# An eight-core transformer block: PE's queue rebuilt, the first sequence scored in fp32

**Profile.** How to read it: one execution, slowest core, us unless ns; L and a number is a source line. 1 busy time by engine, 2 the same in 40 slices (tenths; PEclk the granted TensorE clock), 3 DMA queues, 4 the chain that set the end, 5 groups by cost and what they waited for, 6 DMA issues and landing times.

```text
span 89.0 us, 1830 instructions; the slowest of 8 cores (88.5 to 89.0 us)
## 1 busy us (share of the span) xinstructions
PE 79.0 (89%) x514; PEld 50.4 (57%) x514; DVE 71.2 (80%) x319; ACT 57.7 (65%) x138; POOL 45.8 (51%) x107
## 2 busy tenths in 40 slices
PE   4999999899999999999999999999999897788300
PEld 3745888666539857896455949787525342242000
DVE  4266767999935586879999989989999998999760
ACT  2335242986999999922969969705598968557200
POOL 5680005405074362158330220088799989999870
PEclk9999999999999999999999999999999999999965
DMA  0219600000000000000000000000000300001411
GB/s 26 42 20 254 186 15 0 11 0 0 0 0 0 0 0 11 0 4 0 0 0 0 11 0 0 0 0 0 0 0 7 118 0 0 4 0 62 174 59 59
DMA packets 3469, 2.37 MB, mean 27 GB/s; under 512 B 482, under 2 KB 3072, under 8 KB 3460
## 3 DMA queue, kind: packets, MB, share of 16 engines
q1 hardware_dynamic: 3450, 2.25, 8.4%
q10 hardware_dynamic: 10, 0.01, 0.0%
HBM read 1.21 MB, written 1.05 MB: 25 GB/s over the span
## 4 chain that ended last, share of the span: by engine, by line
PE 37%; DVE 29%; POOL 13%; ACT 10%; issue 6%; POOLq 1%; DVEq 0%; ACTq 0%
DVE acc L1237 11%; PE ps_o L542 9%; PE ps_s L526 5%; POOL half_sums L1609 4%; PE ps_b L364 4%; ACT th L802 3%; POOL out_sb L1625 3%; ACT y_odd L838 2%; DVE acc L1226 2%; POOL rstd L1568 2%; ACT probs L811 2%; PE ps_y L469 2%; PE ps_y L376 2%; PE ps_a L490 2%; PE ps_o L490 2%
## 5 line engine op out<-in xcount | busy, mean ns | idle before, releaser
L542 PE MATMUL ps_o<-u,probs 128*128 128x129 f32 x128 | 15.9, 277 | 0.2 <-ACT probs L811 0.2
L542 PEld LDWEIGHTS ps_o<-u,probs 128*128 128x128 f32 x128 | 15.1, 192 | 1.2 <-ACT probs L811 0.7
L838 ACT ACTIVATE y_odd<-ps_y,combine_y 128x128 f32<-128x128 f32 x40 | 11.5, 374 | 5.4 <-PE ps_y L607 4.2
L1237 DVE SCALAR_TENSOR_TENSOR acc<-ps_y,combine_y,acc 128x128 f32<-128x128 f32 x40 | 13.8, 345 | 0.6
L802 ACT ACTIVATE th<-ps_s,unscale 128x512 f32<-128x512 f32 x16 | 10.4, 690 | 2.2 <-PE ps_s L526 2.1
L1609 POOL TENSOR_TENSOR half_sums<-y_odd 128x512 f32<-128x512 f32 (+1 forms) x9 | 10.4, 1153 | 0.2 <-ACT y_odd L838 0.2
L607 PE MATMUL ps_y<-expert_hi,h2T_hi 128*128 128x512 f16 x20 | 7.6, 378 | 1.1 <-DVE acc L1237 0.8
L1237 DVE SCALAR_TENSOR_TENSOR acc<-ps_s,combine_y,acc 128x128 f32<-128x128 f32 x24 | 8.3, 345 | 0.2
L811 ACT ACTIVATE probs<-th 128x1024 f32<-128x1024 f32 x8 | 8.2, 1053 | 0.1
L1561 POOL TENSOR_TENSOR rstd<-var,minus_half 128x4 f32<-128x4 f32 x4 | 4.1, 1017 | 6.9 <-DVE var L1081 6.7
L607 PE MATMUL ps_y<-expert_hi,h2T_lo 128*128 128x512 f16 x20 | 7.6, 379 | 0.0
(11 more groups left out here) (254 smaller groups left out, 185.7 us busy)
## 6 DMA issues: line engine op xcount, KB each, us to landing
out_dram<-out_sb SPq DMA_DIRECT2D x3, 256.0 KB, 2.3
expert_w<-in_L_ffn_expert_w_dram SPq DMA_DIRECT2D x1, 512.0 KB, 5.9
beta_w<-in_L_ffn_beta_w_dram SPq DMA_DIRECT2D x1, 512.0 KB, 7.0
out_dram<-out_sb SPq DMA_DIRECT2D x2, 128.0 KB, 1.7
attn_w<-n_attention_weights_dram SPq DMA_DIRECT2D x1, 64.0 KB, 2.7
emb<-in_L_tok_emb_weight_dram SPq DMA_DIRECT2D x1, 56.0 KB
conv<-n_L_tok_conv_weight_dram ACTq DMA_DIRECT2D x1, 1.0 KB
emb<-in_L_tok_emb_weight_dram SPq DMA_DIRECT2D x1, 6.5 KB
```

The costliest lines, as they stand in the source:

```text
L542: last = nc.tensor.matmul(o, probs[b % 2][:, t, s * P:(s + 1) * P], u1[b][:, t, 0:D + 1], start=(t == 0), stop=(t == J - 1))
L838: last = nc.scalar.activation(y_odd[i // 2 % 4][:, i % 2, n, :], y, ACT.Copy, scale=combine_y[b][:, j, HE + n:HE + n + 1])
L1237: nc.vector.scalar_tensor_tensor(acc[b][:, j, :], y_slot(b, j)[0][0][:, e * D:(e + 1) * D], combine_y[b][:, j, e:e + 1], acc[b][:, j, :], ...
```

**Starting point.**

- median of 3 runs: 91.48 us (91.43 to 92.09)
- profiled execution, its own time: 90.77 us
- span in the profile, slowest core: 89.0 us (cores: 88.5 to 89.0)
- PE busy: 79.0 us (89%), 514 instructions
- VectorE (DVE) busy: 71.2 us (80%), 319 instructions
- ScalarE (ACT) busy: 57.7 us (65%), 138 instructions
- GpSimd (POOL) busy: 45.8 us (51%), 107 instructions
- chain that ended last: PE 37%, DVE 29%, POOL 13%, ACT 10%, issue 6%

**Computes.**

```python
h = tok(x)                        # embedding (max-abs fake-quantized), 2-tap depthwise conv (fake-quantized), relu
h = h + attn(layernorm(h))        # proj = u @ W; scores = tanh(proj @ u.T); softmax(scores) @ u
h = h + ffn(layernorm(h))
# ffn: logits = x @ gate_w + mean(ins @ rmod_w); softmax; top 2 of 8 experts
#      gam = mean(ins @ gamma_w.T);  bet = einsum('nh,ehd->ed', ins, beta_w) / 16
#      out = sum over the chosen e of p_e * (gam_e * (x @ expert_w_e + expert_b_e) + bet_e)
```

**Change tried.** Sequence 0 is projected and scored with fp32 matmuls; its hi and lo halves and their splits are gone, and ScalarE copies the fp32 transposes out instead. `bias_products`, `spread_bias_max` and `centre_experts(0)` move ahead on PE and write other PSUM banks, the quantization steps are found in two parts, the tokens' rows sit in a cleared 128-row tile, several matmuls with an identity become transposes, and the calls of all four queues are reordered. The core of the diff:

```diff
-        y_row = sb("y_row", [B, S], fp16)
+        y_row = sb("y_row", [P, S], fp16)
+        uT_first = sb("uT_first", [P, S], fp32)
+        pT_first = sb("pT_first", [P, S], fp32)
...
+            def project_first():
+                pe.wait_ge(loaded["attn"], 16)
+                pe.wait_ge(utlo_done[0], 1)
+                nc.tensor.matmul(ps_a[:, :], attn_w[:, :], uT_first[:, :], start=True, stop=True).then_inc(p_mm, 1)
+
+            def scores_first(t):
...
+                nc.tensor.matmul(ps_s[t % 2][:, :], uT_first[:, t * P:(t + 1) * P], pT_first[:, :],
+                                 start=True, stop=True).then_inc(s_mm, 1)
...
             def bias_products():
-                pe.wait_ge(expert_hi_done, 2)
+                pe.wait_ge(h_relu, 6)
...
-            keep_warm(ps_b, 6)
+            keep_warm(ps_b, 7)
             turn_conv()
-            keep_warm(ps_b, 2)
+            keep_warm(ps_b, 3)
             spread_conv_max()
-            spread_emb_max()
+            keep_warm(ps_b, 1)
             spread_rows(0)
-            keep_warm(ps_b, 4)
-            spread_taps()
             spread_rows(1)
             keep_warm(ps_b, 1)
-            spread_attn_max()
+            spread_emb_max()
+            keep_warm(ps_b, 2)
+            spread_taps()
+            keep_warm(ps_b, 2)
             spread_rows(2)
             embed(0)
+            spread_rows(3)
             embed(1)
-            spread_rows(3)
-            keep_warm(ps_b, 8)
+            spread_attn_max()
+            keep_warm(ps_b, 2)
+            instruction_means()
+            mean_products()
             embed(2)
+            embed(3)
             turn_u1(0)
-            embed(3)
-            instruction_means()
-            project(0)
-            mean_products()
+            bias_products()
+            project_first()
+            centre_experts(0)
+            turn_u1(1)
+            scores_first(0)
+            scores_first(1)
+            spread_bias_max()
             spread_weight_max()
-            scores(0, 0)
-            scores(0, 1)
-            turn_u1(1)
+            project(1)
+            scores_first(2)
+            scores_first(3)
             centre_gate()
-            scores(0, 2)
-            scores(0, 3)
-            centre_experts(0)
-            centre_experts(1)
-            project(1)
+            scores(1, 0)
+            turn_u1(2)
+            scores(1, 1)
             attend(0, 0)
...
             turn_h2(0, 0)
             turn_h2(0, 1)
...
             gate(0)
-            bias_products()
             attend(1, 0)
-            spread_bias_max()
...
+            def u1_out_first():
+                act.wait_ge(t_mm, 1)
+                nc.scalar.activation(uT_first[:, :], ps_a[:, :], ACT.Copy).then_inc(utlo_done[0], 1)
+
+            def p_out_first():
+                act.wait_ge(p_mm, 1)
+                nc.scalar.activation(pT_first[:, :], ps_a[:, :], ACT.Copy).then_inc(plo_done[0], 1)
...
             relu(0)
             relu(1)
+            means_copy()
             relu(2)
+            relu(3)
+            u1_out_first()
+            norm_1(1)
             attn_out()
-            u1_hi(0)
-            norm_1(1)
-            means_copy()
-            p_hi(0)
-            relu(3)
+            p_out_first()
+            norm_1(2)
+            u1_hi(1)
             tanh(0, 0)
             tanh(0, 1)
-            u1_hi(1)
             exp(0, 0)
+            p_hi(1)
             tanh(0, 2)
             tanh(0, 3)
             exp(0, 1)
-            p_hi(1)
-            experts_hi(0)
-            norm_1(2)
-            experts_hi(1)
+            norm_1(3)
             u1_hi(2)
...
+            make_table()
+            one_hot(2)
+            make_h_scale()
             measure_attn()
-            make_table()
-            scale_attn()
-            one_hot(2)
+            measure_gate()
+            one_hot(3)
             stats_1(0)
...
             norm_1_on_vector(0)
-            one_hot(3)
+            stats_1(2)
             shift_1(1)
-            split_attn()
-            u1_lo(0)
-            measure_experts()
-            stats_1(2)
-            p_lo(0)
             aggregate_1(2)
             take_means()
```

More of the change, by code:

```diff
@@ L276, in tower_kernel @@
         uthi_done = sem("uthi_done")
-        utlo_done = sem("utlo_done")
+        utlo_done = [sem(f"utlo_done{b}") for b in range(B)]
         p_mm = sem("p_mm")
         phi_done = sem("phi_done")
-        plo_done = sem("plo_done")
+        plo_done = [sem(f"plo_done{b}") for b in range(B)]
         s_mm = sem("s_mm")
@@ L383, in turn_conv @@
                 for k in range(2):
-                    last = nc.tensor.matmul(ps_y[1][:, k:k + 1], conv[:, k:2 * D:2], one[:, :], start=True, stop=True)
+                    last = nc.tensor.transpose(ps_o[0][:, k:k + 1], conv[:, k:2 * D:2], one[:, :])
                 last.then_inc(conv_mm, 1)
@@ L389, in spread_conv_max @@
                 pe.wait_ge(conv_max_found, 1)
-                nc.tensor.matmul(ps_s[0][:, 0:P], conv_max[:, :].to_broadcast([P, P]), ident[:, :],
-                                 start=True, stop=True).then_inc(conv_max_mm, 1)
+                nc.tensor.transpose(ps_s[0][:, 0:P], conv_max[:, :].to_broadcast([P, P]), ident[:, :])\
+                  .then_inc(conv_max_mm, 1)
             def spread_emb_max():
                 pe.wait_ge(emb_max_found, 1)
-                nc.tensor.matmul(ps_o[1][:, 0:V], emb_max[0:V, :].to_broadcast([V, P]), ident[0:V, 0:V],
-                                 start=True, stop=True).then_inc(emb_max_mm, 1)
+                nc.tensor.transpose(ps_o[1][:, 0:V], emb_max[0:V, :].to_broadcast([V, P]), ident[0:V, 0:V])\
+                  .then_inc(emb_max_mm, 1)
             def spread_taps():
@@ L410, in spread_attn_max @@
                 pe.wait_ge(attn_max_found, 1)
-                nc.tensor.matmul(ps_s[0][:, 0:P], weight_max[:, 0:1].to_broadcast([P, P]), ident[:, :],
-                                 start=True, stop=True).then_inc(attn_max_mm, 1)
+                nc.tensor.transpose(ps_s[0][:, 0:P], weight_max[:, 0:1].to_broadcast([P, P]), ident[:, :])\
+                  .then_inc(attn_max_mm, 1)
             def spread_weight_max():
-                pe.wait_ge(means_out, 2)
+                pe.wait_ge(h_relu, 4)
                 pe.wait_ge(weight_max_found, 2)
                 for n in range(2):
-                    last = nc.tensor.matmul(ps_y[0][:, n * P:(n + 1) * P],
-                                            weight_max[:, n + 1:n + 2].to_broadcast([P, P]), ident[:, :],
-                                            start=True, stop=True)
+                    last = nc.tensor.transpose(ps_o[0][:, n * P:(n + 1) * P],
+                                               weight_max[:, n + 1:n + 2].to_broadcast([P, P]), ident[:, :])
                 last.then_inc(weight_max_mm, 1)
@@ L444, in centre_gate @@
                 pe.wait_ge(centre_made, 1)
-                pe.wait_ge(gam_ready, 1)
-                nc.tensor.matmul(ps_y[1][:, 0:E], centre[:, :], gate_w[:, :], start=True, stop=True)\
+                pe.wait_ge(scales_ready, 1)
+                nc.tensor.matmul(ps_o[0][:, 2 * P:2 * P + E], centre[:, :], gate_w[:, :], start=True, stop=True)\
                   .then_inc(gate_mm, 1)
             def centre_experts(half):
-                pe.wait_ge(loaded["expert"], 16)
-                pe.wait_ge(centre_made, 1)
                 if half:
-                    pe.wait_ge(gate_ready, 1)
+                    pe.wait_ge(gam_ready, 1)
                 else:
-                    pe.wait_ge(scales_ready, 1)
+                    pe.wait_ge(loaded["expert"], 16)
+                    pe.wait_ge(centre_made, 1)
+                    pe.wait_ge(means_out, 2)
                 es = slice(half * HE, (half + 1) * HE)
@@ L466, in bias_products @@
                 pe.wait_ge(loaded["bias"], 16)
-                pe.wait_ge(expert_hi_done, 2)
+                pe.wait_ge(h_relu, 6)
                 for e in range(E):
-                    nc.tensor.matmul(ps_y[0][:, 0:D], mean_of[:, e * P:(e + 1) * P], beta_w[:, e, :], start=(e == 0), stop=False)
+                    nc.tensor.matmul(ps_o[1][:, 0:D], mean_of[:, e * P:(e + 1) * P], beta_w[:, e, :], start=(e == 0), stop=False)
                 pe.wait_ge(gam_ready, 1)
-                nc.tensor.matmul(ps_y[0][:, 0:D], gam_of[:, :], expert_b[:, :], start=False, stop=True)\
+                nc.tensor.matmul(ps_o[1][:, 0:D], gam_of[:, :], expert_b[:, :], start=False, stop=True)\
                   .then_inc(bias_mm, 1)
@@ L475, in spread_bias_max @@
                 pe.wait_ge(bias_max_found, 1)
-                nc.tensor.matmul(ps_y[0][:, 0:P], bias_max[:, :].to_broadcast([P, P]), ident[:, :],
-                                 start=True, stop=True).then_inc(bias_max_mm, 1)
+                nc.tensor.transpose(ps_o[1][:, D:D + P], bias_max[:, :].to_broadcast([P, P]), ident[:, :])\
+                  .then_inc(bias_max_mm, 1)
```

(245 more changed lines are left out.)

121 lines of the change are left out of this document (58 added, 63 removed).

**After the run.** Change in run time: -5.3%.

| | before | after |
|---|---|---|
| median | 91.46 us (91.19 to 92.09, 4 runs) | 87.32 us (86.15 to 87.97, 4 runs) |
| ratio, 95% interval | | 0.9468 (0.9340 to 0.9595) |
| profiled execution, its own time | 90.77 us | 86.15 us |
| span, slowest core | 89.0 us | 84.4 us |
| first scores start (slowest core) | 20.38 us | 18.39 us |

The account below looks back on a forecast made before the run. PE was taken to bound the middle, VectorE (with GpSimd busy) the end. Savings of 1.9 us on PE and 1.4 on VectorE, overlapping and partly given back to ScalarE, took 1.7 off 91.48: 89.8 us, range 88.0 to 92.0.

Parts of the forecast that it names:

- The first scores will hardly start earlier.: PE's opening: bias products and half of the expert centring (0.94 us) now precede the first scores, so their start hardly moves.
- 1.9 us less on PE's middle: Middle of PE's queue: the bias products, 1.89 us at 34.54 us on the chain of waits, move before the first projection.
- The last embedding: Opening, on the chain: 1.08 us from 16.87 us, to come ahead of the first normalization without waiting for a one-hot.
- fp32 for sequence 0: PE's opening: first projection and four scores in fp32 add 1.4 us of PE; two dropped splits save VectorE 1.4 us.
- The rival: ScalarE's added 1.64 us delays the first tanh and all after, uncaught by the tail: about 92.8 us; slower given 0.18.
- VectorE's tail: End, 65 to 75 us, VectorE busy 9.78 of 10: without two splits, 1.4 us less, it reaches its last additions earlier.

**Why the prediction was wrong.**

The direction was right and the size was not: 1.7 us were forecast, 4.1 us came, and 87.32 us lies outside the range of 88.0 to 92.0.

The main cause of the gain is the rate of TensorE in the opening. Before, an embedding group of eight matmuls took 1.04 us at 9.44 us and 0.61 us from 14.52 us on: PE ran at 1.2 GHz until 11.5 to 13.7 us, although it was busy without a gap from 5 to 10 us. After, the rate is up at 4.5 to 7.2 us. Of the 4.6 us that the span lost, the earlier rate is worth some 3.0 to 3.5 and the rest of the change 1.1, and two comparisons agree on that. With one line of the changed kernel put back, so that the token rows are spread by matmuls of 4 contraction rows instead of 128, the rate rose at 10 to 21 us and the kernel took 92.52 us, 1.0134 (1.0068 to 1.0200) of the time before: the gain was gone, and more. Its core whose rate rose at 12.5 us had a span of 87.5 us, 3.1 above the changed kernel and 1.1 under a core before whose rate rose at 12.2. In the other direction, with only PE's opening filled, the kernel before took 89.76 us, 0.9836 (0.9805 to 0.9868), and its best core had a span of 85.5 us, 3.0 to 3.5 less than the 88.5 to 89.0 before and 1.1 above the changed kernel. The Trainium skill, "TensorE: Matmul & The Clock Gate", section "Part 1: The HAM clock gate (the "warmup" mystery)", states that the array's clock starts at 1.2 GHz and that activity releases 2.4 GHz; the trace agrees on both levels, with 128 columns in 0.104 us and in 0.055 us.

Point by point:

- *"The first scores will hardly start earlier."* This is the step that failed. They start 2.0 us earlier, 18.39 against 20.38 us. The bias products and the half of the expert centring were priced at full rate, rightly, but the embeddings and row matmuls ahead of them ran at 1.2 GHz before, and the sum held no term for their getting faster. The first two embeddings alone went from 3.55 to 1.96 us on the chain of waits, and so the first scores came sooner although the added work does stand before them.
- *"1.9 us less on PE's middle", by moving the bias products ahead.* Failed as well. Taken out of the kernel before, they gave nothing: PE then waited 1.31 us for ScalarE's exp in their place, and a core that kept its rate took 68.5 us from its first scores to its end, against 68.6 to 68.7 before. The time even rose, to 92.14 us; on five cores the rate rose about 1 us later in the opening, which the edit does not explain, and on two of them PE lost its rate after the gap (granted clock 0.82 from 35 to 40 us). A busy share of 9.93 of 10 did not show that PE bounded the middle. In the new place they fill a wait too, and without them the changed kernel took 87.01 us. From the first scores to the first accumulator the time did fall by 1.5 us, from 24.0 to 22.5, but that this is near 1.9 does not bear out the step.
- *The last embedding, no longer behind a one-hot that came after the first normalization.* Right: it starts at 12.46 us instead of 16.87.
- *fp32 for sequence 0: 1.4 us more of PE, in an opening "which waits for ScalarE's tanh and exp anyway", and 1.4 us less on VectorE.* The price was near (0.86 us for one fp32 matmul of 512 columns where 0.94 was taken), the effect was put too low: with the halves put back the kernel took 89.85 us. The first scores then come 2.1 us later on a core that kept the rate (85.6 us), and on three of eight cores the rate fell after a wait of 1.54 us ahead of the projection (the slowest took 88.2 us). The lateness of the attention weights, for which only the halves wait, is part of that.
- *The rival, ScalarE's second normalization ahead of the first tanh.* It did come there, but the first tanh starts at 19.76 us instead of 21.23, since all before it had moved forward.
- *VectorE's tail.* From the start of the first accumulator to the end the time went from 44.6 to 43.6 us, 1.1 us by the unrounded values; the accumulator itself starts 3.5 us earlier. That is near the 1.4 us argued for VectorE, but which of the moved calls gave it was not isolated, so the nearness may be luck.

What stays open: from the first scores to the end the changed kernel takes about 65.9 instead of 68.7 us, and which of the moved calls gives that was not isolated. Part of it is work now done ahead of the first scores. Why 4 rows delay the rate, and why one core loses it after a wait that another gets over, no run here shows.

**What to carry to other kernels.**

Before summing a change to an opening, compare the starts of matmuls of the same shape early and late: if the early ones lie twice as far apart (here eight took 0.83 us and later 0.44), the clock is the term to price, and a PE busy 5.00 of 5 us did not tell it. Here matmuls of 4 contraction rows kept PE's row full while the rate stayed low, and a cleared tile with all 128 rows, for the same columns, brought it sooner (4.5 to 7.2 us instead of 10 to 21); it is worth trying where an opening has such matmuls. A filler that "costs" PE time may be what holds the rate (without the bias products two of eight cores lost it), so look at what PE would wait for in its place before counting it as a saving.

**What the runs showed of the hardware.**

- The number of contraction rows moved the time at which the rate rose: with row matmuls of 4 rows it rose at 10 to 21 us, with 128 rows at 4.5 to 7.2, in programs otherwise alike. Ahead of the rise the next matmul starts 0.43 us after a row matmul of 512 columns on 128 rows (the changed kernel), and 0.61 to 0.62 us after one on 4 rows (the kernel before).
- The granted clock read 1.00 from 5 to 10 us, where the durations were those of 1.2 GHz: the trace has no clock record ahead of the first rise (13.72 us on core 5 of the kernel before). From there on the records follow the durations, as in a fall to 0.50 from 18 to 20 us on one core. The Trainium skill, "TensorE: Matmul & The Clock Gate", section "Seeing it yourself", warns that clock events in a trace can be unreliable; here what is missing is the low stretch at the start, and the durations decide.
- Cores of one execution differed by 4.8 us in span with the same program, by when their rate rose (10 against 21 us).
- Gaps of 0.87 and 0.34 us of PE, with fp32 transposes between them, preceded a fall to 1.2 GHz on two of eight cores; three others with the same gaps kept the rate, as did three with a shorter first gap (0.55 to 0.78 us). A gap of 1.31 us preceded a fall on two of eight cores, and one of 1.54 us on three of eight, where all eight had the gap.
